# First attention of a four-layer block: queries that carry the row maximum, and scores computed key-major

**Profiler page.** The page is one execution under the profiler, slowest core; times in us unless marked ns, Lnnn a source line. Parts: engine busy times, 40 slices in busy tenths (PEclk is TensorE's granted clock), DMA queues, the critical chain, the costliest instruction groups (busy, mean ns, idle before and its releaser), DMA issues.

```text
span 73.7 us, 1338 instructions; the slowest of 8 cores (73.0 to 73.7 us)
## 1 busy us (share of the span) xinstructions
PE 62.2 (84%) x430; PEld 37.1 (50%) x430; DVE 52.0 (71%) x127; ACT 42.3 (57%) x173; POOL 29.8 (40%) x38
## 2 busy tenths in 40 slices
PE   5999797398998578999499899999799998998450
PEld 2334465374765336643175289776465553446120
DVE  0079977977999489999949973656899884064440
ACT  0610249999989995983339321399999910112300
POOL 6230049999455799507100020006959730002000
PEclk9999999965899999999999999999999999999999
DMA  0958899999830000000000000000000000000004
GB/s 8 273 69 203 288 371 406 316 348 330 308 118 0 0 4 0 0 0 0 0 9 0 0 0 0 0 0 0 0 0 9 4 0 0 0 0 0 0 0 142
DMA packets 2312, 5.91 MB, mean 80 GB/s; under 512 B 385, under 2 KB 897, under 8 KB 2050
## 3 DMA queue, kind: packets, MB, share of 16 engines
q1 hardware_dynamic: 2016, 5.69, 24.4%
q10 hardware_dynamic: 290, 0.15, 0.7%
HBM read 5.57 MB, written 0.26 MB: 79 GB/s over the span
## 4 chain that ended last, share of the span: by engine, by line
PE 34%; DVE 21%; ACT 17%; DMA 12%; issue 7%; POOL 3%; SPq 1%; DVEq 1%; ACTq 0%
DMA wf<-in_wf 12%; ACT prob L445 11%; PE SC L218 7%; PE SC L305 5%; PE PT L235 4%; PE O L289 3%; ACT wa L468 3%; PE O L270 2%; DVE bn L557 2%; POOL rs L821 2%; DVE nmax L613 2%; DVE probt L624 2%; PE PT L427 2%; DVE wt L635 2%; PE A L270 2%
## 5 line engine op out<-in xcount | busy, mean ns | idle before, releaser
L445 ACT ACTIVATE prob<-SC,nmax 128x128 f32<-128x128 f32 x64 | 22.8, 422 | 2.8 <-DVE nmax L613 2.8
L826 POOL TENSOR_TENSOR prob<-prob,prec 128x512 f32<-128x512 f32 x14 | 14.7, 1059 | 10.8 <-DVE prec L618 10.8
L445 ACT ACTIVATION_READ_ACCUMULATOR prob<-SC,nmax 128x1 f32 x64 | 16.6, 263 | 0.0
L613 DVE TENSOR_REDUCE nmax<-SC 128x4 f32<-128x512 f32 x16 | 10.7, 678 | 2.7 <-PE SC L218 2.6
L821 POOL TENSOR_TENSOR rs<-ve,halfm 128x1 f32<-128x1 f32 x4 | 2.4, 604 | 20.0 <-DVE ve L561 20.0
L235 PE MATMUL PT<-w,prob 128*128 128x128 f32 x56 | 9.6, 300 | 0.9 <-POOL prob L826 0.7
L235 PEld LDWEIGHTS PT<-w,prob 128*128 128x128 f32 x56 | 6.5, 148 | 4.6 <-POOL prob L826 2.8
L843 POOL TENSOR_SCALAR ws<-wf,inv 128x512 f32<-128x512 f32 x4 | 6.5, 1633 | 4.8 <-DMA wf<-in_wf 4.8
L624 DVE COPY probt<-PT 128x512 f32<-128x512 f32 x11 | 7.4, 677 | 0.4 <-PE PT L235 0.2
L193 PE MATMUL SC<-warm_src 128*128 128x512 bf16 x20 | 6.9, 505 | 0.9 <-POOL warm_src L850 0.9
L218 PE MATMUL SC<-k,q 64*128 64x256 f32 x32 | 5.0, 436 | 2.3 <-ACT prob L445 1.8
(11 more groups left out here) (150 smaller groups left out, 105.9 us busy)
## 6 DMA issues: line engine op xcount, KB each, us to landing
wf<-in_wf SPq DMA_DIRECT2D x2, 512.0 KB, 9.1
wq<-in_wq SPq DMA_DIRECT2D x1, 1024.0 KB, 10.8
wo<-in_wo SPq DMA_DIRECT2D x1, 1024.0 KB, 12.6
wkv<-in_wkv SPq DMA_DIRECT2D x1, 512.0 KB, 10.5
wlow<-in_wlow SPq DMA_DIRECT2D x1, 272.0 KB, 12.6
x<-in_x SPq DMA_DIRECT2D x1, 256.0 KB, 2.8
ctxn<-in_ctxn SPq DMA_DIRECT2D x1, 256.0 KB, 9.1
ctxt<-in_ctxt SPq DMA_DIRECT2D x1, 256.0 KB, 10.7
```

Of the source, the lines that this page charges most:

```text
L445: last = act.activation(prob[:, n % P_BUFS, h, :], SC[n % S_BANKS][:, h * P:(h + 1) * P], ACT.Exp, bias=nmax[:, n, h:h + 1], accum_out=psu ...
L613: dve.tensor_reduce(nmax[:, n, :], SC[n % S_BANKS][:, :].rearrange("p (h j) -> p h j", h=BH), AX_X, ALU.max, negate=True).then_inc(S["nmax ...
L826: pool.tensor_tensor(at, at, prec[:, n, :].unsqueeze(2).to_broadcast([P, BH, P]), ALU.mult)\
```

**Starting point.**

- time, median of 3 runs: 77.34 us (75.88 to 77.52)
- profiled execution: 75.56 us, span of its slowest core 73.7 us (all cores 73.0 to 73.7)
- busy in the span: TensorE 62.2 us, VectorE 52.0, ScalarE 42.3, GpSimd 29.8
- chain that ended last: TensorE 34%, VectorE 21%, ScalarE 17%, DMA 12%
- granted TensorE clock, 13 to 21 us: 0.80 and 0.77 of full speed; 1.00 in the other stretches from 0 to 45 us

**Computes.**

```python
# layer 1, per core: 4 patches (windows) of 128 columns, 8 heads of 8 channels
q = einsum('ed,bdw->bew', Wq, layernorm(x)) + bq      # 64 x 128 per window
k = einsum('ed,bdw->bew', Wk, layernorm(x)) + bk
val = einsum('ed,bdw->bew', Wv, ctx) + bv
scores = einsum('bhdi,bhdj->bhij', q, k) / sqrt(8)
scores = where(mask > 0, scores, -1e9)
attn = softmax(scores)                                # rows of 128 keys
o = gelu(einsum('bhij,bhdj->bhdi', attn, val), exact)
x = x + tanh(g0) * (einsum('de,bew->bdw', Wo, o) + bo) * mask
# layer 2
q_w = clip(w / weight_scale, -448, 448).astype(float8_e4m3)   # 512 x 512, in 4 chunks of 128 rows
x = x + tanh(g1) * quantised_linear(layernorm(x), q_w)
```

**Patch.** The scores are computed twice. The first time query-major, one unit being half a window's heads (4 heads, 2 units per window), for the row maxima alone; the maxima go into spare columns (nmx), TensorE turns them into spare rows of a PSUM bank, and VectorE adds them to the queries (qs), so that the second product, with a row of ones in the keys, gives scores less their maximum, key-major. One ScalarE exponential of 128 x 512 per unit makes the probabilities as the value product wants them. A column of ones in the values gives the row sums; each window's output is copied, transposed, divided by its sums, and transposed back. TensorE issues the first scores of unit u+2 between the two head halves of the second scores of unit u. The normalising on GpSimd, the transposes of probabilities, their copies and the summing by ScalarE are gone from the first attention. The weight rounding of chunks 0 to 2 moves to GpSimd, as one clamp and two subtractions per chunk; chunk 3 is rounded by VectorE. The scaling on GpSimd gets a second operation (times 1.0). Head rows lie in slots of 32 partitions. The second attention keeps its work.

```diff
         HALF = DM // 2
+        K0P, Q0P, V0P, KV1 = [SC[2], PT[0], O], [SC[1], PT[1]], O, O
+        O0 = [O, O, O, PT[1]]
+        O0T = [SC[0][:, HALF:HALF + P], PT[0][:, 0:P], PT[0][:, P:2 * P], PT[0][:, 2 * P:3 * P]]
+        ON0T = A
...
+        def side(u):
+
+            return (0, 1, 1, 0)[u % 4]
+
+        def half_at(u):
+
+            return slice(2 * SLOT * side(u), 2 * SLOT * (side(u) + 1))
+
+        def slot_at(u, s):
+
+            first = (2 * side(u) + s) * SLOT
+            return slice(first, first + SLOT)
...
+            def scores0(u):
+
+                w = u // 2
+                if w == 0:
+                    pe.wait_ge(S["k0"], TWO)
+                else:
+                    pe.wait_ge(S["k0_act"], min(w, 2) * TWO)
+                pe.wait_ge(S["q0"], min(w, 1) + 1)
+                if u >= PAIRS:
+                    pe.wait_ge(S["probs0"], u - PAIRS + 1)
+                for s in range(2):
+                    at = slot_at(u, s)
+                    mm(PAIR[u % PAIRS][:, s, 0:HALF].rearrange("p (a j) -> p a j", a=TWO), q0[at, w * P:(w + 1) * P],
+                       k0[at, w, :, :], start=True, stop=True).then_inc(S["scores0"], 1)
+
+            def add_max(u):
+
+                pe.wait_ge(S["nmx"], u + 1)
+                if u > 0:
+                    pe.wait_ge(S["qs"], u)
+                mm(A[half_at(u), 0:P], nmx[:, u, :], ident, start=True, stop=True)\
+                    .then_inc(S["mt_mm"], 1)
+
+            def flipped(u, heads=range(TWO)):
+
+                pe.wait_ge(S["qs"], u + 1)
+                w = u // 2
+                for two in heads:
+                    for s in range(2):
+                        at = slot_at(u, s)
+                        last = mm(PAIR[u % PAIRS][:, s, two * P:(two + 1) * P], k0[at, w, two, :],
+                                  qs[at, w * P:(w + 1) * P], start=True, stop=True)
+                        if two == TWO - 1:
+                            last.then_inc(S["flipped"], 1)
+
+            def values0(w, two):
+
+                pe.wait_ge(S["probs0"], 2 * w + 2)
+                if w == 0 and two == 0:
+                    pe.wait_ge(S["v0"], 1)
+                if w > 0 and two == 0:
+                    pe.wait_ge(S["oraw"], w)
+                for half in range(2):
+                    u = 2 * w + half
+                    for s in range(2):
+                        last = mm(O0[w][slot_at(u, s), 0:P], v0[:, w, 2 * side(u) + s, two, :],
+                                  prob[:, u % P_BUFS, TWO * s + two, :], start=two == 0, stop=two == TWO - 1)
+                if two == TWO - 1:
+                    last.then_inc(S["pv0"], 1)
...
+            def out0_flip(w):
+
+                if w < 2:
+                    pe.wait_ge(S["oraw"], w + 1)
+                else:
+                    pe.wait_ge(S["oraw_dve"], w - 1)
+                    pe.wait_ge(S["on0"], w)
+                pe.transpose(O0T[w], oraw[:, w, :], ident).then_inc(S["o0t_mm"], 1)
+
+            def out0_back(w):
+
+                pe.wait_ge(S["on0"], w + 1)
+                pe.transpose(ON0T[0:E0, w * P:(w + 1) * P], on0[:, w, :], ident).then_inc(S["on0t_mm"], 1)
...
+            add_max(0)
+            scores0(1)
+            for u in range(UNITS):
+                flipped(u, [0])
+                if u == 0:
+                    keys0_mm(2)
+                if u == 1:
+                    pe.wait_ge(LD["ctxn"], 16)
+                    pe.wait_ge(S["k0_act"], 2 * TWO)
+                    for w in range(WIN):
+                        last = mm(V0P[:, w * E0:(w + 1) * E0], ctxn[:, w * P:(w + 1) * P], w0[:, WV0:WV0 + E0],
+                                  start=True, stop=True)
+                    last.then_inc(S["v0_mm"], 1)
+                if u == 4:
+                    pe.wait_ge(S["probs0"], 4)
+                    out0_flip(0)
+                if u + 2 < UNITS:
+                    scores0(u + 2)
+                flipped(u, [1])
+                if u == 6:
+                    pe.wait_ge(S["probs0"], 6)
+                    out0_flip(1)
+                if u + 1 < UNITS:
+                    add_max(u + 1)
+                if u >= 2:
+                    values0((u - 2) // 2, u % 2)
+            last_values0(UNITS - 2)
+            last_values0(UNITS - 1)
+            out0_flip(WIN - 2)
+            out0_flip(WIN - 1)
+            pe.wait_ge(LD["wkv1"], 16)
+            pe.wait_ge(LD["ctxt"], 16)
+            for w in range(WIN - 1):
+                out0_back(w)
+            keys1_mm(0)
+            out0_back(WIN - 1)
+            for c in range(1, NCH):
+                keys1_mm(c)
             pe.wait_ge(S["gelu"], 1)
             pe.wait_ge(LD["wo0"], 16)
             for h in range(2):
                 mm(Y[h][:, 0:HALF], wo0[:, :], g0[:, h * HALF:(h + 1) * HALF], start=True, stop=True)\
                     .then_inc(S["y_mm"], 1)
...
+            def probs0(u):
+                act.wait_ge(S["flipped"], 2 * (u + 1))
+                if u >= P_BUFS:
+                    act.wait_ge(S["pv0"], (u - P_BUFS) // 2 + 1)
+                act.activation(prob[:, u % P_BUFS, :, :].rearrange("p (s a) i -> p s (a i)", s=2),
+                               PAIR[u % PAIRS][:, :, 0:HALF], ACT.Exp, scale=SCALE0).then_inc(S["probs0"], 1)
+
+            def out0_copy(w):
+                act.wait_ge(S["pv0"], w + 1)
+                act.activation(oraw[:, w, :], O[:, 0:P], ACT.Copy).then_inc(S["oraw"], 1)
...
-            probs(0)
-            probs(1)
-
-            act.wait_ge(S["zeroed"], 2)
+            queries0(0)
+            keys0(1)
+            queries0(1)
+            probs0(0)
+            keys0(2)
+            probs0(1)
+            weight_size(0)
...
             last.then_inc(S["v0"], 1)
-            for n in range(2, BANKS):
-                probs(n)
-                if n in (2, 4, 6):
-                    weight_size(n // 2)
-                if n - 2 in ACT_COPIES:
-                    probt_copy(n - 2)
-            act.wait_ge(S["pv"], BANKS)
-            act.activation(g0[:, :], O[:, :], ACT.Gelu, bias=cst[:, BV:BV + 1]).then_inc(S["gelu"], 1)
+            for u in range(2, UNITS):
+                probs0(u)
+                if u in (2, 4, 6):
+                    weight_size(u // 2)
+                if u in (3, 5):
+                    out0_copy((u - 3) // 2)
+            act.activation(spare[:, :], halfm[:, :], ACT.Gelu)
+            act.wait_ge(S["on0t_mm"], WIN)
+            act.activation(g0[:, :], ON0T[0:E0, :], ACT.Gelu, bias=cst[0:E0, BV:BV + 1]).then_inc(S["gelu"], 1)
 
...
+            def row_max0(u):
+                dve.wait_ge(S["scores0"], 2 * (u + 1))
+                dve.tensor_reduce(nmx[:, u, :].rearrange("p (s c) -> p s c", s=2)[:, :, MAX_ROW:MAX_ROW + TWO],
+                                  PAIR[u % PAIRS][:, :, 0:HALF].rearrange("p s (a j) -> p s a j", a=TWO), AX_X,
+                                  ALU.max, negate=True).then_inc(S["nmx"], 1)
+
+            def shifted_queries(u):
+                at = slice(u // 2 * P, (u // 2 + 1) * P)
+                dve.wait_ge(S["mt_mm"], u + 1)
+                dve.wait_ge(S["q0"], min(u // 2, 1) + 1)
+                dve.tensor_tensor(qs[half_at(u), at], A[half_at(u), 0:P], q0[half_at(u), at], ALU.add)\
+                    .then_inc(S["qs"], 1)
+
+            def out0_copy(w):
+                dve.wait_ge(S["pv0"], w + 1)
+                dve.tensor_copy(oraw[:, w, :], O0[w][:, 0:P]).then_inc(S["oraw_dve"], 1)
+
+            def out0_scale(w):
+                dve.wait_ge(S["o0t_mm"], w + 1)
+                heads = O0T[w].rearrange("p (h c) -> p h c", h=H0)
+                dve.reciprocal(rec0[:, w, :], heads[:, :, SUM_COL]).then_inc(S["rec0"], 1)
+                dve.wait_ge(S["rec0"], w + 1)
+                dve.tensor_tensor(on0[:, w, :].rearrange("p (h d) -> p h d", h=H0), heads[:, :, 0:DH0],
+                                  rec0[:, w, :].unsqueeze(2).to_broadcast([P, H0, DH0]), ALU.mult)\
+                    .then_inc(S["on0"], 1)
...
+            def weight_round(c):
+
+                dve.wait_ge(S["ws"], c + 1)
+                dve.wait_ge(S["wa"], c + 1)
+                dve.scalar_tensor_tensor(out=wt[:, c, :], in0=wa[:, c, :], scalar=FP8_FLOOR, in1=ws[:, c, :],
+                                         op0=ALU.max, op1=ALU.subtract).then_inc(S["wt"], 1)
+                dve.wait_ge(S["wt"], c + 1)
+                dve.scalar_tensor_tensor(out=wu[:, c, :], in0=wa[:, c, :], scalar=FP8_FLOOR, in1=wt[:, c, :],
+                                         op0=ALU.max, op1=ALU.subtract).then_inc(S["wu_dve"], 1)
 
             dve.memset(erow[:, :], 0.0).then_inc(S["erow"], 1)
...
+            dve.wait_ge(S["zeroed"], 3)
+            for u in range(UNITS):
+                row_max0(u)
+                if u == 6:
+                    out0_scale(0)
+                shifted_queries(u)
+            out0_scale(1)
+            out0_copy(2)
+            out0_scale(2)
+            out0_copy(3)
```

(180 more changed lines are left out.)

221 lines of the change are left out of this document (80 added, 141 removed).

**Effect.** The edit cost 19.7% of the run time.

The changed kernel takes 90.97 us (median of 4 runs, 90.85 to 91.06) where the kernel before takes 76.73 (4 runs): a ratio of 1.197, 95% interval 1.191 to 1.202. (Ratios here leave out the slow executions, in which one half of the chip ran longer than the other at a lower clock or the time was over 1.5% above the fastest, so they differ a little from the quotient of the medians.) It is slower by 14 us, where 74.2 us was forecast, and also 12 us beyond the slow case that the forecast named.

A forecast was written before the change was run, and what follows sets the result against it. Until y0 at 30.54 us the first attention, above all ScalarE, was taken to bound the kernel. With the weight path setting y0 near 27.4, 3.1 us earlier, 77.3 - 3.1 = 74.2 us was predicted, range 72.2 to 77.4.

The forecast's parts named there:

- the slow case that the forecast named: GpSimd's float32 scaling and clamp stay at 1.56 us, y0 starts near 31.9, kernel 78.7 us; slower by over 2%: 0.14.
- The exponentials: First attention, ScalarE: eight exponentials of 128x512 at about 0.75 us, 6 us, replace 32 taking 11.4 us without sum reads.
- A unit of 1.6 to 1.8 us: New attention loop: row maximum (0.68 us), turned maxima, addition to queries and second scores take 1.6 to 1.8 us per unit.
- The loop from 8.5 to 22.5 us and y0 near 26: First attention: eight units start near 8.5 us, end near 22.5; output transposes, gelu and projection bring y0 near 26.
- GpSimd starting at 10.23 us: Weight path: GpSimd starts at 10.23 us, 4.5 us per chunk; three chunks and fourth scaling end near 24.7, y0 near 27.4.
- The rival, that the two-operation passes stay at 1.56 us: GpSimd's float32 scaling and clamp both stay at 1.56 us, GpSimd ends at 29.9, kernel 78.7 us; slower by over 2%: 0.14.
- What follows being unchanged: After y0: work is unchanged, so nearly all of the 3.1 us gained before y0 should reach the end.

**Why the prediction was wrong.**

The main cause of the outcome is TensorE's clock. In the profiled execution of the changed kernel it is at half its rate from about 8 to 46 us: the value projection, eight products that both kernels have, takes 1.94 us instead of 1.1, on all eight cores. Thirteen more dummy matmuls (products whose result nobody reads), on all 128 partitions and all over by about 15 us, bring the kernel from 91.0 to 79.6 us and change none of its own work. So at least 11.4 of the 14.2 us are the clock's, as the dummies cost something themselves. That it is the clock and not the added instructions is shown by a kernel with one dummy per unit, whose cores in 48 executions took 75.7 to 76.8 us where their mean clock was 0.985 or more, and 87.2 to 87.9 where it was 0.82.

Why the clock was lost: the attention before had score products on 64 partitions and transposes on 128. The new one's scores use 32 at a time, at its start TensorE waits for the first keys and queries between small pieces, and the warm-up (the dummy matmuls at the very start) is four dummies shorter. The old warm-up alone gave 88.05 us (one run): the clock then lasted until 14 to 17 us and fell, and came back inside the loop, at about 21 and 27 us, on two cores of eight. With the old warm-up, four dummies before the loop and three in every unit (a unit is half a window's heads), all on 128 partitions, it held (81.8 us); with the same dummies on 32 partitions it did not (94.2 us). So the rows at work matter. How much of the fall is due to the 32-row products and how much to the waits at the start was not separated. The short warm-up in the kernel before gave 79.7 us against 76.2 (one run each), with the clock back by about 21 us.

The Trainium skill, "TensorE: Matmul & The Clock Gate", section "What's actually happening", says that the throttled state is the default and that activity releases it; the trace agrees in part. The clock is 0.50 up to 45 us and 0.91 in the next 4 us, under products on all partitions; but TensorE was busy for 4.00 of 4.00 us in earlier stages at 0.50 too (9 to 13 and 21 to 25 us on core 1), so being busy was not enough. The same page, section "Seeing it yourself", warns that the clock's events in a trace can be unreliable; here too, since core 3 records 1.00 while its value projection takes 1.94 us.

Step by step:

- The exponentials: eight passes of 128x512 instead of 32 of 128x128 with their reads. Forecast 6 us in all, measured 4.8. Right in direction, a little too high, and off the path.
- A unit of 1.6 to 1.8 us. This is where the forecast failed: it took TensorE's durations at full clock and never asked whether the new work keeps it. At half clock the additions to the queries are 2.3 to 3.5 us apart in the steady units, each turn filled by TensorE. At full clock (dummies before the loop only) the last five turns take 1.57 to 2.14 us, so the size was near right for that state.
- The loop from 8.5 to 22.5 us and y0 near 26. Mis-sized even at full clock: the first addition to the queries came at 10.25 us, the third waited until 16.64, behind the second half of the keys on ScalarE, the value projection and five of the dummies, and the last came at 25.27. The output's way (copies, two transposes per window, gelu, projection) ended at 31.8 us, 4.8 us after the last exponential, where about 3.5 had been allowed for it. The steady turns were counted nearly right, the start and the tail too short.
- GpSimd starting at 10.23 us. The scaling did, the clamp did not: it needs ScalarE's size of the chunk (its absolute value, scaled), which the change puts behind two exponentials, a wait that the forecast left out. At full clock it began at 17.68, in the changed kernel at 21.17. The chunk itself, forecast at 4.5 us, took 22.45 - 17.68 = 4.8. The forecast had the last scaling end at 24.7; it ended at 32.0, and y0 started at 33.4 and not 27.4. VectorE's two passes on the fourth chunk, forecast at about 1.0 us each, took 0.69.
- The rival, that the two-operation passes stay at 1.56 us: they took 0.61 to 0.69. The slow side came from elsewhere.
- What follows being unchanged: true from the fp8 transposes on (37.1 us against 36.9), not between y0 and them. With TensorE's mean products late and in part at half rate, 2.84 us more were lost there.

The remaining 2.7 us at full clock (79.6 against 76.9, a ratio of 1.04 with an interval from 1.002 to 1.081, from two runs) go with the later y0 (33.4 us against 30.5). An estimate of 0.6 us or more of them is the dummies' own: with the old warm-up alone the value projection started at 13.43 us instead of 14.61, and GpSimd's first clamp at 17.11 instead of 17.68, both on core 0. How far above the old kernel the change stays at full clock is therefore known only roughly, but no gain was seen: the shortest span of a core in any run of the changed kernel, with dummies or without, was 75.7 us, against 73.0 to 73.7 in the profiled execution of the kernel before. That ScalarE's order is worth the 1.6 us between projection and y0 is read from the trace and was not run.

**What to carry to other kernels.**

A change that moves time onto TensorE in products of few partitions has to be costed at both clock levels; before trusting the full one, ask what keeps many of the array's rows at work, above all at the start, where it waits. Compare a product that both kernels have before comparing anything else. And where a chain of passes moves to another engine, its start is set by its last input, not by the moment the engine is free.

**What the runs showed of the hardware.**

- Both levels of the clock tend to last. The same units, with no dummies among them, ran from about 17 us on at a granted clock of 1.00 on all eight cores where it was up when they began. Where it was down, it stayed at 0.50 until 38 us or later on six cores, and came back at about 21 and 27 us on two.
- With TensorE equally busy, dummies on 128 partitions held the clock through the first attention on all eight cores of one execution, and the same on 32 lost it in 13 of 16 executions of a core.
- The record of the clock can read 1.00 on a core that is at half rate (core 3: 1.94 us for a projection that took 1.08 us on core 3 with the clock held; two cores of the kernel before with the short warm-up: 1.97 us against 1.10, recorded mean 0.999).
- GpSimd's scaling of 128x512 float32 took 1.56 us with one operation and 0.69 us with a multiplication by 1.0 added, on the same data; the work of VectorE beside it differs between the kernels, so the cause isn't isolated. Its subtraction of two such tensors took 1.27 us. The Trainium skill, "GPSIMD Engine Reference", section "3.1 Elementwise — side-by-side cycle accounting", gives about 2.6 cycles per element for two inputs, an estimate of 1.1 us for 512 elements at 1.2 GHz; the trace is 0.16 us above it.
